# Attention steps written out, the down adapter's low-rank term as one stacked pass, small loads moved behind the first weights

### Which function is being tuned?

```python
# L1, per row b (F = 1376, rank 16, SCALE = 0.5, idx = itok_B_2_6)
gate = x @ W_gate.T + (x @ A_gate[idx].T) @ B_gate[idx].T * SCALE
up   = x @ W_up.T   + (x @ A_up[idx].T)   @ B_up[idx].T   * SCALE
act  = silu(gate) * up
x    = x + act @ W_down.T + (act @ A_down[idx].T) @ B_down[idx].T * SCALE
# L3, per row: 32 query heads, 8 key heads of 128, 512 cached keys and 128 new ones
q, k, v = x @ Wq.T, x @ Wk.T, x @ Wv.T
q, k    = rope(rmsnorm(q, q_norm_w)), rope(rmsnorm(k, k_norm_w))
scores  = q @ concat(cache_k, k).T / sqrt(128)      # cached keys masked by length
x       = x + (softmax(scores) @ concat(cache_v, v)) @ Wo.T
```

### What does the change do?

It does three things. The attention steps, and SyncE's loads of them and of the hidden tiles, are written out as straight code on all engines, with constants in the waits; the counter increments (`settle`) that stood beside waits on registers go. The down adapter's low-rank term becomes one pass of 96 rows: B is stacked as high, high, low for the two rows of a pair, the rank product as high, low, high, the other row's places being zero. The stack of B is gathered through a scratch in DRAM and split by GpSimd during the hidden tiles. At the start the ids go behind the table `aw`, the gathers of the gate and up adapters wait for W, those of the down adapter stand behind the stacking of the others, and GpSimd's five small broadcasts wait for the second quarter of x; the loads of W_down move into the hidden tiles.

```diff
@@ -330,27 +330,16 @@
             if not (isinstance(v, int) and v <= 0):
                 eng.wait_ge(s, v)
 
-        def settle(eng, n):
-
-            if not isinstance(n, int):
-                eng.sem_inc(passed)
-
         def over_steps(eng, step):
 
 
-            step(0, 0, 0, 0)
-            step(1, 1, 1, 0)
-            with eng.Fori(1, NB // 2 - 1) as c:
-                step(2 * c, 0, None, 0)
-                step(2 * c + 1, 1, None, 0)
-            with eng.Fori(1, BLOCKS) as k:
-                for phase in range(-2, 2):
-                    step(NB * k + phase, phase % 2, phase, k)
-                with eng.Fori(1, NB // 2 - 1) as c:
-                    step(NB * k + 2 * c, 0, None, k)
-                    step(NB * k + 2 * c + 1, 1, None, k)
-            step(STEPS - 2, 0, None, BLOCKS)
-            step(STEPS - 1, 1, None, BLOCKS)
+            for n in range(STEPS):
+                near = n % NB if n % NB < 2 else n % NB - NB
+                blk = (n + 2) // NB
+                if near >= -2 and blk < BLOCKS:
+                    step(n, n % 2, near, blk)
+                else:
+                    step(n, n % 2, None, blk)
 
         def over_hidden(eng, tile):
 
...
     act_l = Region(r_w + 16 * KB, 44 * KB).take("act_l", [P, NB, FT, T], F32R)
     y = Region(r_w, 16 * KB)
     gu_h = [y.take(f"gu_h{i}", [P, 2, KD, P], F32R) for i in range(2)]
-    b_down = Region(y.at, 2 * KB).take("b_down", [P, D])
-    bd_l = y.take("bd_l", [P, D], F32R)
-    bd_h = y.take("bd_h", [P, D], F32R)
-    td_pad = y.take("td_pad", [P, NB, P])
+    bd_raw = Region(y.at, 8 * KB).take("bd_raw", [STACK, PAIRS, D])
+    bd = y.take("bd", [STACK, PAIRS, D], F32R)
+    bd_round = Region(r_w + 60 * KB, 4 * KB).take("bd_round", [STACK, 2, D], F32R)
     y = Region(r_arena, 8 * KB)
     gu_l = [y.take(f"gu_l{i}", [P, 2, KD, P], F32R) for i in range(2)]
     y = Region(r_arena, 38 * KB + 512)
     for i, at_w2 in enumerate((r_arena, r_w)):
         w2_raw.append(Region(at_w2, 8 * KB).take(f"w2_raw{i}", [P, KD, D]))
         w2_l.append(Region(at_w2, 8 * KB).take(f"w2_l{i}", [P, KD, D], F32R))
-    td_h, td_l = ([y.take(f"td_{n}{i}", [P, T], F32R) for i in range(2)] for n in "hl")
+    td = [y.take(f"td{i}", [STACK, T], F32R) for i in range(2)]
+    td_pad = y.take("td_pad", [P, 2, COPIES, 2, R])
     y = Region(r_kv + 4 * KB, 8 * KB)
     x2_h, x2_l = ([y.take(f"x2_{n}", [P, KD, T], F32R)] * (NB - 1) for n in "hl")
     x2_last = Region(r_arena, 4 * KB)
+        TD_TURNED = [ps[0:STACK, 2 * i, 384:384 + P] for i in range(2)]
 
         def sem(name):
             return ctx.enter_context(nc.semaphore(name))
...
 
         @block.sync
         def _(sp):
+            sp.dma_start(aw[:], a["aw"]).then_inc(aw_loaded, 16)
             sp.dma_start(ids[:], a["ids"]).then_inc(rows_loaded, 16)
-            sp.dma_start(aw[:], a["aw"]).then_inc(aw_loaded, 16)
             for q in range(PAIRS):
                 sp.dma_start(xa[:, q], a["x"][q]).then_inc(x_loaded[q], 16)
             sp.dma_start(w0[:], a["w0"]).then_inc(w0_loaded, 16)
             sp.wait_ge(rows_loaded, 16)
             rows = [sp.value_load(ids[0:1, b:b + 1], min_val=0, max_val=15) for b in range(NB)]
+            sp.wait_ge(w0_loaded, 16)
             for b in range(NB):
-
-                row = rows[b]
-                for name, dst in (*a_raw.items(), ("a_down", a_down)):
-                    sp.dma_start(dst[:, b], a[name][ds(row, 1)].rearrange("o p k r -> (o p) k r")).then_inc(lora_loaded, 16)
-                sp.dma_start(b_down[b * R:(b + 1) * R, :], a["b_down"][ds(row, 1)].rearrange("o r f -> (o r) f")
-                             ).then_inc(lora_loaded, 16)
+                for name, dst in a_raw.items():
+                    sp.dma_start(dst[:, b], a[name][ds(rows[b], 1)].rearrange("o p k r -> (o p) k r")).then_inc(lora_loaded, 16)
+            def load_gu(f, par):
+                wait(sp, up_done, 2 * f - 2)
+                sp.dma_start(w_gu[par][:], a["w_gu"][ds(f, 1)].rearrange("o p g k n -> (o p) g k n")
+                             ).then_inc(gu_loaded[par], 16)
+
+            def load_b(f, par):
+                wait(sp, up_done, 2 * f - 2)
+                sp.dma_start(b_raw[par][:].rearrange("s q g n -> s q (g n)"), b_dram[ds(f, 1)].rearrange("o q c e (r n) -> (c e r) (o q) n", r=R)).then_inc(b_loaded[par], 16)
+
+            load_gu(0, 0)
+            load_gu(1, 1)
             for b in range(NB):
                 sp.dma_start(b_dram[:, b // 2, :, b % 2],
                              a["b_gu"][ds(rows[b], 1)].rearrange("o f r n -> (o f) (r n)").unsqueeze(1).to_broadcast([FT, COPIES, 2 * R * P])
                              ).then_inc(b_stacked, 16)
-
-            def load_gu(f, par):
-                wait(sp, up_done, 2 * f - 2)
-                sp.dma_start(w_gu[par][:], a["w_gu"][ds(f, 1)].rearrange("o p g k n -> (o p) g k n")
-                             ).then_inc(gu_loaded[par], 16)
-
-            def load_b(f, par):
-                wait(sp, up_done, 2 * f - 2)
-                sp.dma_start(b_raw[par][:].rearrange("s q g n -> s q (g n)"), b_dram[ds(f, 1)].rearrange("o q c e (r n) -> (c e r) (o q) n", r=R)).then_inc(b_loaded[par], 16)
-
-            load_gu(0, 0)
-            load_gu(1, 1)
             sp.wait_ge(b_stacked, 16 * NB)
             load_b(0, 0)
             load_b(1, 1)
+            sp.wait_ge(lora_loaded, 16 * 2 * NB)
+            for b in range(NB):
+                sp.dma_start(a_down[:, b], a["a_down"][ds(rows[b], 1)].rearrange("o p k r -> (o p) k r")).then_inc(lora_loaded, 16)
+                sp.dma_start(bd_dram[:, b % 2, :, b // 2],
+                             a["b_down"][ds(rows[b], 1)].to_broadcast([COPIES, R, D])).then_inc(b_stacked, 16)
+
             def load_down(n, f0, f1):
                 part = int(f0 >= SPLIT_F)
                 sp.dma_start(wd_raw[part][:, f0 - part * SPLIT_F:f1 - part * SPLIT_F, W_COLS],
                              a["w_down"][f0:f1].rearrange("f p n -> p f n")).then_inc(wd_loaded[n], 16)
 
-            sp.wait_ge(x1_high, 2)
-            sp.wait_ge(tables_stored, 64)
-            load_down(0, 0, SPLIT_F)
-            sp.wait_ge(t_full, 4)
-            load_down(1, SPLIT_F, FT)
-            with sp.Fori(1, FT // 2) as c:
-                for par in range(2):
-                    load_gu(2 * c + par, par)
-                    load_b(2 * c + par, par)
-            load_gu(FT - 1, 0)
-            load_b(FT - 1, 0)
+            for f in range(2, FT):
+                load_gu(f, f % 2)
+                load_b(f, f % 2)
+                if f == 3:
+                    sp.wait_ge(tables_stored, 64)
+                    load_down(0, 0, SPLIT_F)
+                if f == 4:
+                    load_down(1, SPLIT_F, FT)
+                if f == 5:
+                    sp.wait_ge(b_stacked, 16 * 2 * NB)
+                    sp.wait_ge(lora_loaded, 16 * 3 * NB)
+                    sp.dma_start(bd_raw[:], bd_dram.rearrange("c e r q n -> (c e r) q n")).then_inc(lora_loaded, 16)
 
             def load_w2(b):
                 wait(sp, l2_out, b - 1)
...
                 if keys:
                     wait(sp, kc_low, 2 * m - 2)
-                    settle(sp, m)
                 if values:
                     wait(sp, vc_low, 2 * m - 2)
             load_weights(sp, W_O[1], 0)
-            with sp.Fori(1, STEPS // 2) as c:
-                load_step(2 * c, 0)
-                load_step(2 * c + 1, 1)
+            for m in range(2, STEPS):
+                load_step(m, m % 2)
...
         def _(pool):
-            for dst, name in ((len_i, "lens"), (lang_i, "lang")):
-                pool.dma_start(dst[:], a[name].partition_broadcast(P)).then_inc(ids_loaded, 16)
-            pool.dma_start(inv_f[:], a["inv_f"].partition_broadcast(P)).then_inc(ids_loaded, 16)
-            pool.dma_start(norm_w[:, 0, :], a["q_norm"].partition_broadcast(P)).then_inc(ids_loaded, 16)
-            pool.dma_start(norm_w[:, 1, :], a["k_norm"].partition_broadcast(P)).then_inc(ids_loaded, 16)
-            pool.memset(td_pad[:], 0.0).then_inc(td_zero, 1)
-            pool.wait_ge(lora_loaded, 16 * 4 * NB)
+            pool.wait_ge(x_loaded[1], 16)
+            for dst, name in ((len_i, "lens"), (lang_i, "lang")):
+                pool.dma_start(dst[:], a[name].partition_broadcast(P)).then_inc(ids_loaded, 16)
+            pool.dma_start(inv_f[:], a["inv_f"].partition_broadcast(P)).then_inc(ids_loaded, 16)
+            pool.dma_start(norm_w[:, 0, :], a["q_norm"].partition_broadcast(P)).then_inc(ids_loaded, 16)
+            pool.dma_start(norm_w[:, 1, :], a["k_norm"].partition_broadcast(P)).then_inc(ids_loaded, 16)
+            pool.wait_ge(lora_loaded, 16 * 2 * NB)
 
             for name, dst in a_pair.items():
                 for c in range(COPIES):
...
+            pool.wait_ge(lora_loaded, 16 * (3 * NB + 1))
+            high, low = slice(0, 2 * 2 * R), slice(2 * 2 * R, STACK)
```

(60 more changed lines are left out.)

### What did one profiled run look like?

The page is one execution under the profiler, slowest core; times in us unless marked ns, Lnnn a source line. Parts: engine busy times, 40 slices in busy tenths (PEclk is TensorE's granted clock), DMA queues, the critical chain, the costliest instruction groups (busy, mean ns, idle before and its releaser), DMA issues. The chain is left out here.

```text
span 1416.3 us, 31654 instructions
## 1 busy us (share of the span) xinstructions
PE 1380.5 (97%) x7384; PEld 1159.6 (82%) x7384; DVE 975.2 (69%) x2066; ACT 858.6 (61%) x2193; POOL 623.5 (44%) x786
## 2 busy tenths in 40 slices
PE   6999999998999999999999999999999999999997
PEld 5788889976888888878888788788887888888885
DVE  5944455676777667787777687777766877776774
ACT  3232243456766667776666677766666766666663
POOL 3100000024555556655555565555555655555552
PEclk9999999999999999999999999999999999999999
DMA  6632224443122124232111233222213232222210
GB/s 184 205 132 78 78 94 141 164 148 105 53 54 57 54 54 144 82 91 54 53 54 54 82 113 91 78 56 55 54 54 111 86 114 61 64 53 56 54 53 15
DMA packets 128321, 119.62 MB, mean 84 GB/s; under 512 B 86921, under 2 KB 108554, under 8 KB 125242
## 3 DMA queue, kind: packets, MB, share of 16 engines
q1 hardware_dynamic: 119058, 80.24, 19.7%
q0 software_dynamic: 7984, 33.73, 7.4%
q10 hardware_dynamic: 1152, 4.19, 0.7%
HBM read 109.70 MB, written 12.71 MB: 86 GB/s over the span
## 5 line engine op out<-in xcount | busy, mean ns | idle before, releaser
L1360 ACT CAST pt_h<-ps 128x512 fp32r<-128x512 f32 x320 | 184.4, 587 | 227.4 <-PE ps L1007 222.8
L629 POOL TENSOR_SCALAR prob<-prob,rden 128x640 f32<-128x640 f32 x256 | 212.1, 834 | 242.5 <-DVE rden L1846 242.4
L1852 DVE TENSOR_TENSOR pt_l<-ps,pt_h 128x512 fp32r<-128x512 f32 x320 | 217.2, 687 | 135.2 <-ACT pt_h L1360 133.0
L1841 DVE CUSTOM_DVE_ANT_0 ps<-ps,mask,rs_q 128x640 f32<-128x640 f32 x256 | 226.6, 885 | 22.6 <-PE ps L991 20.0
L1354 ACT ACTIVATE prob<-ps,negmax 128x640 f32<-128x640 f32 x256 | 205.5, 804 | 60.2 <-DVE negmax L1841 58.2
L1007 PE MATMUL ps<-ident,prob 128*128 128x128 f32 x1280 | 182.9, 273 | 0.0
L1007 PEld LDWEIGHTS ps<-ident,prob 128*128 128x128 f32 x1280 | 154.6, 141 | 25.5 <-POOL prob L629 0.6
L732 PE MATMUL ps<-w_h,x_hl 128*128 128x512 f32 x384 | 159.1, 414 | 3.3 <-DVE acc L1864 1.8
L734 PE MATMUL ps<-w_h,x_hl 128*128 128x512 f32 x384 | 150.9, 393 | 0.0
L733 PE MATMUL ps<-w_l,x_hl 128*128 128x512 f32 x384 | 150.2, 391 | 0.0
L623 POOL TENSOR_TENSOR part_s<-q_raw,turn 128x512 f32<-128x512 f32 x62 | 80.2, 1294 | 109.3 <-ACT q_raw L1329 109.3
(11 more groups left out here) (261 smaller groups left out, 3321.7 us busy)
## 6 DMA issues: line engine op xcount, KB each, us to landing
kc<-in_k_cache SPq DMA_DIRECT2D x512, 32.0 KB, 1.7
vc<-in_v_cache SPq DMA_DIRECT2D x512, 32.0 KB, 1.7
x_hl<-x_scratch POOLq DMA_DIRECT2D x30, 512.0 KB, 3.9
w_raw<-in_w SPq DMA_DIRECT2D x8, 1024.0 KB, 5.0
turn<-turn_scratch SPq DMA_DIRECT2D x31, 256.0 KB, 2.7
w_raw<-in_wq POOLq DMA_DIRECT2D x6, 1024.0 KB, 5.6
w_raw<-in_wo POOLq DMA_DIRECT2D x6, 1024.0 KB, 5.9
w_gu<-in_w_gu SPq DMA_DIRECT2D x11, 512.0 KB, 3.8
```

The costliest lines, as they stand in the source:

```text
L629: pool.tensor_scalar(prob[s][:, h], prob[s][:, h], rden[:, s, h:h + 1], 1.0, ALU.mult, ALU.mult).then_inc(prob_ready, 1)
L1360: act_e.copy(pt_h[(s + t) % 2][:], ps[:, PT[t % 2]]).then_inc(pt_high, 1)
L1841: dve.tensor_tensor_reduce(x, x, mask[par][:], rs_q[:, s, h:h + 1], 3.4e38, ALU.add, ALU.min, negmax[:, s, h:h + 1]).then_inc(masked, 1)
L1852: dve.tensor_tensor(pt_l[x][:], ps[:, PT[t % 2]], pt_h[x][:].bitcast(F32), ALU.subtract).then_inc(pt_low, 1)
```

### What were the times without the change?

| | |
|---|---|
| median of the timed executions | 1414.1 us |
| the profiled execution | 1417.97 us, span 1416.3 us |
| TensorE (PE) busy | 1380.5 us, 97% |
| VectorE (DVE), ScalarE (ACT), GpSimd (POOL) busy | 69%, 61%, 44% |
| granted TensorE clock | 0.996 of full speed |
| instructions recorded | 31654 |

### What happened to the run time?

About level: a run takes 0.45% less time than it did.

| | before | after |
|---|---|---|
| median of the timed executions | 1414.4 us (7) | 1409.1 us (7), 1406.0 to 1410.2 |
| ratio to before, 95% interval | | 0.9955 (0.9943 to 0.9967) |
| the profiled execution, its span | 1417.97, 1416.3 us | 1406.23, 1404.4 us |
| TensorE busy | 1380.5 us, 97% | 1373.9 us, 98% |
| instructions recorded | 31654 | 27109 |

The change makes the kernel faster by 5.3 us by the medians, 6.4 us by the ratio (0.0045 x 1414.4). The seven times of after stand in two groups: three at 1406.0 to 1406.3 us with a mean granted clock of 0.998, four at 1409.1 to 1410.2 us with 0.995 or 0.996.

The account below looks back on a forecast made before the run. The prediction took TensorE's own stream as the bound. Its terms, 3.7 us (down adapter), 5 (attention) and 1 (start), summed to about 10 us, giving 1404 us, range 1396 to 1411.

Parts of the forecast that it names:

- the three terms: Down adapter's low-rank passes 3.7 us, written-out attention 5 us, kernel start 1 us; together about 10 us saved.
- the written-out attention: Attention, 600 to 1200 us: 3 us from visible TensorE idle time plus 2 us from tighter issue, 5 us saved.
- half of TensorE's visible idle time: Attention, 600 to 1200 us: of gaps of 0.9, 3.4 and 2.6 us, visible 7 us, 3 us saved.
- tighter issue in all 28 looped steps: Attention: without loop overhead partly hidden by overlapping matmuls, steps issue slightly tighter, estimated at 2 us saved.
- The opposing case: Attention: fetching longer straight code stalls TensorE 0.5 us per formerly looped step, 14 us lost, about 1423 us; slower: 0.07.
- 16 x 0.23 = 3.7 us, nearly all of it on the path: Down stage: low-rank term drops from three passes per row to one; sixteen passes leave a stretch without TensorE idle time.
- The start: Kernel start: TensorE waits 9.5 us for x's first cast; table ahead of ids and moved broadcasts save 1 us.

### Why the prediction held, and which of its terms did not

The forecast was 1404 us, 10 us faster, with a range of 1396 to 1411; measured are 1409.1 us, 5.3 us faster by the medians. The direction and the range held, the range by 2 us and not without luck. Of the three terms one was right in size for a wrong reason, one was too small, and the one that seemed surest was worth nothing.

**The main cause: two jumps of a loop over a long body.** The forecast gave the written-out attention 5 us: half of TensorE's visible idle time, and tighter issue in all 28 looped steps. Writing out the outer loop alone, with the inner loops kept, gives 4.2 us by the ratio (1409.4 against 1414.2 us by the medians), so the size was near, but by luck, for the reason was not the one given. Looped steps cost next to nothing: after four of them the same matmul stands 3.38 us ahead where it stood 3.33 us ahead at the start of attention. The cost sat behind the outer loop's two jumps back, 3.9 and 2.7 us in the profiled execution, of which 1.2 us at 853 us belong to a stray wait for a load that no other trace shows. Behind the first jump nine packets of code arrive within 17 us while engines stand idle without a semaphore to explain it: 0.6 us on TensorE, 2.0 on ScalarE, 3.5 on GpSimd. ScalarE's delay reaches TensorE through VectorE as a second wait of 0.9 us. In repeated passes of the inner two-step loops no code is moved at all. With the outer loop written out this idle time is gone. That the engines waited for just these packets is the likely reading, since both come and go together; the profile does not say whose code a packet holds.

The Trainium skill, "Advanced Engine Details and Errata", section "ISA Cache", gives TensorE 128 KB for instructions and the other engines 32 KB, in lines of 16 KB. The trace agrees as far as it goes: one queue moves packets of 16 KB, and nine of them, about 147 KB, from 528 to 727 us, while the outer body is first run; a second queue moves packets of 8 KB.

**The opposing case had it the wrong way round.** It said that straight code, being longer, would stall TensorE on fetching and cost 14 us. Straight code also comes in by transfers, without a stall: in 727 to 796 us the kernel after moves eight packets of code, and TensorE shows no idle time without a semaphore there. Nor is there much more of it: over the whole kernel the two code queues moved 1.46 MB before and 1.67 MB after. It is behind the jump that engines stall. Writing out only the inner loops, which lengthens the body and keeps the jump, made the kernel slower, 1419.4 us.

**The step that failed: "16 x 0.23 = 3.7 us, nearly all of it on the path".** Sixteen passes fall out of the down stage, and the forecast took each as time saved. The stacked pass alone took 1415.5 us against 1414.2. The forecast read the down stage, in which TensorE has no idle time, as TensorE setting the pace. It was tied with VectorE: in the kernel before, the low part of x2 (the finished row, which the L2 product takes next) ended at 243.17 us and TensorE's next product started at 243.27, and matmul records that overlap hid that wait. Once 0.46 us per row fell out of TensorE, it waited 0.33 us, shown as a new idle entry, and the row took 12.59 us, as before (12.58). Over the whole down stage the pass gave 0.75 us, and a longer wait early in the kernel with a half clock behind it took that back. Moving one 1.61 us split of VectorE behind that chain set the gain free: the down stage became 2.9 us shorter, and the changed kernel so reordered takes 1405.5 us.

**The start was sized too low.** The forecast allowed 1 us and let the order of ids and table share in it. Moving GpSimd's five broadcasts behind x alone brings the first matmul from 9.45 to 6.66 us and 2.4 us of the time (ratio 0.9983). They carry almost nothing, but 55 of their packets took 20.5% of the transfer engines' time from 2 to 8 us, just when x was to land.

**What was not foreseen, and what stays open.** Fewer gathers in front let GpSimd copy adapter rows at 24 us instead of 30, beside VectorE's gating: operations of 0.22 us take up to 0.44, and TensorE waits 2.4 us there instead of 1.8. The Trainium skill, "SBUF — State Buffer", section "SBUF: two separate sides", says that VectorE and GpSimd share one pair of ports under an exclusive lock, which a VectorE operation with two inputs in SBUF takes too. These operations have two inputs, and with the copies held back they take 0.22 us again, which agrees. In two traces, of the stacked pass alone and of the reordered kernel, the wait grew to 2.9 and 2.7 us, and the clock then stood at half speed for 3.4 us. All ten runs with the stacked pass alone have a mean clock of 0.995 or 0.996, where 16 of 22 runs of before have 0.997 or more. With the copies held back in the changed kernel four runs lay at 1406.1 to 1407.6 us, without it four of seven lay at 1409 us or above. That those four owe their 3 us to this wait is likely, not shown: the profiled run of the changed kernel was one of the three near 1406 us, and a half clock at the end of the kernel, which cost the profiled run of before 1.6 us with no early one, is a rival.

The three parts add up within their intervals: 4.2 and 2.4 us, less 1.1 for the stacked pass, make 5.5 us, between the 5.3 and 6.4 us of the whole. The held gathers, the order of ids and the moved loads of W_down were not run alone.

### What carries over to other kernels?

In this kernel hardware loops over two steps cost next to nothing, and a loop over a long body cost 1 to 3 us at each jump back: look at the code transfers and the idle time behind a jump, and write out the loop with the long body first, not the short one. A busy share of 100% does not say that an engine sets the pace: before its work is cut, look at what ends within 0.1 us of its next start on another engine. Keep small broadcasts off the transfer engines while the first operands land: here 55 packets with 0.01 MB took a fifth of their time.

### What did the runs show of the hardware?

- Idle time behind a jump comes at several engines at once and differs between executions: between the matmuls at 784 and 1169 us the outer loop cost 6.5 us in the profiled run of before (1.2 of them the stray wait for a load) and 2.4 us in that of the stacked pass alone, against the kernel with the outer loop written out.
- Writing out the inner loops under a kept outer loop was 5.5 us slower than before, with a TensorE wait of 2.1 us at each jump.
- The granted clock went to half speed after TensorE had waited 2.7 or 2.9 us early in the kernel, and stayed full after waits of 1.5 to 2.4 us at the same place.
- It was also at half speed for part of the last 27 us in the profiled run of before (0.91), where the same place in the changed kernel had 1.00.
